# Four residual blocks on one core: loads issued at once, two taps of a depthwise convolution as diagonal matmuls, new orders

**Profile.** How to read it: one execution, slowest core, us unless ns; L and a number is a source line. 1 busy time by engine, 2 the same in 40 slices (tenths; PEclk the granted TensorE clock), 3 DMA queues, 4 the chain that set the end, 5 groups by cost and what they waited for, 6 DMA issues and landing times. The chain is left out here.

```text
span 210.6 us, 3260 instructions
## 1 busy us (share of the span) xinstructions
PE 175.1 (83%) x860; PEld 121.0 (57%) x860; DVE 174.3 (83%) x440; ACT 121.6 (58%) x267; POOL 86.0 (41%) x172
## 2 busy tenths in 40 slices
PE   2895299888978999999899988899898998978262
PEld 1551273644643588489688556759595685943120
DVE  5594378275899798978999999999799998988992
ACT  3253036877889997947848959242657544245510
POOL 7626014144164315334657486765315457202000
PEclk9999755998899999999999999999999999999757
DMA  5349500010000101001000010010000010101002
GB/s 159 113 48 229 124 12 12 3 27 19 6 14 14 25 3 25 2 3 25 2 3 12 0 37 3 0 39 26 15 0 3 0 37 0 42 0 37 0 0 75
DMA packets 8273, 6.29 MB, mean 30 GB/s; under 512 B 6080, under 2 KB 6848, under 8 KB 8160
## 3 DMA queue, kind: packets, MB, share of 16 engines
q1 hardware_dynamic: 8256, 6.09, 11.9%
HBM read 2.94 MB, written 1.57 MB: 21 GB/s over the span
## 5 line engine op out<-in xcount | busy, mean ns | idle before, releaser
L480 PE MATMUL bank<-xw,bumps 128*128 128x192 f32 x256 | 44.7, 328 | 0.0
L480 PEld LDWEIGHTS bank<-xw,bumps 128*128 128x128 f32 x256 | 41.8, 190 | 3.8 <-issue 3.5
L1085 POOL TENSOR_TENSOR msq<-moments 96x2 f32<-96x2 f32 x24 | 6.8, 281 | 43.7 <-DVE moments L1270 43.7
L1096 POOL TENSOR_TENSOR ln_rstd<-ln_var,weights 128x4 f32<-128x4 f32 x8 | 8.9, 1111 | 29.9 <-ACT squared L786 29.9
L1481 DVE SCALAR_TENSOR_TENSOR bank<-above,weights,bank 112x512 f32<-112x512 f32 x24 | 18.0, 751 | 0.7
L1132 POOL TENSOR_TENSOR xw<-x_pix,weights 128x384 f32<-128x384 f32 x16 | 16.0, 1026 | 6.3 <-ACT x_pix L847 6.3
L1481 DVE SCALAR_TENSOR_TENSOR bank<-below,weights,bank 112x512 f32<-112x512 f32 x24 | 18.0, 751 | 0.5
L1256 DVE BATCH_NORM_STATS2 stats<-x 96x6 f32<-96x256 f32 x48 | 17.7, 410 | 0.2
L1089 POOL TENSOR_TENSOR rstd<-gvar,weights 96x2 f32<-96x2 f32 x24 | 16.7, 696 | 1.9
L517 PE MATMUL bank<-prod,weights 128*128 128x512 f32 x16 | 9.8, 699 | 7.0 <-DVE prod L1487 7.0
L393 PEld LDWEIGHTS bank<-weights,v_hs 96*128 96x128 f32 x64 | 9.6, 228 | 6.3 <-issue 4.5
(11 more groups left out here) (171 smaller groups left out, 450.8 us busy)
## 6 DMA issues: line engine op xcount, KB each, us to landing
out_channels<-x_out SPq DMA_DIRECT2D x8, 192.0 KB, 2.1
x_all<-x_channels SPq DMA_DIRECT2D x1, 768.0 KB, 8.6
weights<-weights_packed SPq DMA_DIRECT2D x1, 709.0 KB, 8.9
lines<-strip SPq DMA_DIRECT2D x4, 128.0 KB, 3.9
x_all<-x_channels SPq DMA_DIRECT2D x2, 192.0 KB, 3.9
x_all<-x_channels SPq DMA_DIRECT2D x1, 384.0 KB, 5.2
weights<-weights_packed SPq DMA_DIRECT2D x1, 338.0 KB, 4.6
seq<-gu_col SPq DMA_DIRECT2D x8, 32.0 KB, 2.0
```

The costliest lines, as they stand in the source:

```text
L480: last = mm(p_conv[co][:, 0:NP * C], bumps[:, n, q:q + P8, :].rearrange("p a b -> p (a b)"), xw[j % 2][:, n, ci, :, :].rearrange("p a b -> ...
L1096: tt(ln_rstd[:, :], ln_var[:, :], w("mhalf")[:, 0:2 * NP], ALU.pow).then_inc(s["ln_rstd_done"], 1)
```

**Starting point.**

| what | value |
|---|---|
| median of 3 runs | 211.67 us (211.45 to 212.18) |
| the profiled execution's own time | 212.42 us |
| its span, first to last instruction | 210.6 us |
| busy: PE, DVE, ACT, POOL | 175.1, 174.3, 121.6, 86.0 us |

**Task.**

```python
x = x + L0(_gn(x))   # four linear scans (rows, columns, both directions) and a gate from a LayerNorm MLP
x = x + L1(_gn(x))   # max over four shifted differences, 1x1 convolution, BatchNorm, GELU
x = x + L2(_gn(x))   # depthwise 11x11 convolution, its kernels made from 4 bumps
x = x + L3(_gn(x))   # 1x1, 8x8 FFT filter, depthwise 3x3, gelu(x1) * x2, 1x1
```

```python
t = conv(t, w_dw, depthwise, 3x3, 'SAME')
x1, x2 = t[:, :48], t[:, 48:]
g = gelu(x1) * x2
return einsum('bchw,oc->bohw', g, w_out)
```

**Change tried.** Loads: the late weights and the rest of x are issued before the wait for the strip.

```diff
             load_x(2, 4, "x_third")
+            load_weights("late", None)
+            load_x(4, PAIRS, "x_rest")
             sp.wait_ge(s["strip_done"], 1)
...
-                    sp.dma_start(lines[:, m, half, :], rows).then_inc(s["lines_loaded"], 16)
-            load_weights("late", None)
+                    sp.dma_start(lines[:, m, half, :], rows).then_inc(s[f"lines_{m}{half}"], 16)
...
             to_blocks(0)
-            load_x_rest()
             from_blocks(0)
```

The strip on DVE: what needs the powers up to 8 first, then the last seven powers straight from PSUM (toeplitz then waits for each of the four transfers by itself):

```diff
             powers(4)
-            powers(8)
+            link(tt(strip[:, 15, :], w("id32", 0, 32)[:, 0:S], w("id32", 0, 32)[:, S:2 * S], ALU.add))
+            ts(strip[:, 15, :], strip[:, 15, :], 2.0, None, ALU.mult)
+            dve.wait_ge(s["powers_done"], 8)
+            tt(strip[:, 16:24, :], pw_a[:, 0:8, 0:S], pw_a[:, 0:8, S:2 * S], ALU.add)
+            tt(strip[:, 14:6:-1, :], pw_a[:, 0:8, 0:S], pw_a[:, 0:8, S:2 * S], ALU.add)
+            dve.wait_ge(s["setup_pe"], got + 1)
+            last_powers = bank[4][0:32, 0:7 * 32].rearrange("p (a b) -> p a b", a=7)
+            copy(pw_b[:, 0:7, 0:S], last_powers[:, :, S:2 * S]).then_inc(s["powers_done"], 1)
             dve.wait_ge(s["powers_done"], 9)
-            tt(strip[:, 16:31, :], pw_a[:, :, 0:S], pw_a[:, :, S:2 * S], ALU.add)
-            tt(strip[:, 14::-1, :], pw_a[:, :, 0:S], pw_a[:, :, S:2 * S], ALU.add)
...
+            tt(strip[:, 24:31, :], last_powers[:, :, 0:S], pw_b[:, 0:7, 0:S], ALU.add)
+            tt(strip[:, 6::-1, :], last_powers[:, :, 0:S], pw_b[:, 0:7, 0:S], ALU.add).then_inc(s["strip_done"], 1)
```

```diff
-DVE_TAPS = 8
-ORDER_OF_TAPS = (3, 5, 0, 1, 2, 6, 7, 8)
+DVE_TAPS = 7
+PE_TAPS = (4, 3)
+ORDER_OF_TAPS = (5, 0, 1, 2, 6, 7, 8)
...
+            def tap_products(j):
+                if j == 0:
+                    pe.wait_ge(s["diagonals_ready"], 1)
+                pe.wait_ge(s["centre_done"], j + 1)
+                for i, t in enumerate(PE_TAPS):
+                    last = mm(p_taps[j % 2][0:CP, :], diagonals[:, i, :], tap_view(j, t), start=i == 0,
+                              stop=i == len(PE_TAPS) - 1)
+                last.then_inc(s["first_tap_done"], 1)
...
-                f(p_taps[j % 2][0:CP, :], p_taps[j % 2][0:CP, :], ACT.Copy, scale=w("wdw", 0, CP)[:, 4:5]
-                  ).then_inc(s["first_tap_done"], 1)
+            def tap_diagonals():
...
+                    last = f(diagonals[:, i, :], w("ident", 0, CP)[:, 0:CP], ACT.Copy,
+                             scale=w("wdw", 0, CP)[:, t:t + 1])
```

```diff
-            keep_clock(2)
             first_norm_means(2, 4)
-            keep_clock(1)
+            spread_filter()
             scan(0)
             layer_norm_products(1)
             project(1)
-            keep_clock(1)
-            spread_filter()
             keep_clock(1)
             transpose_h1(0)
             change0(0)
             layer_norm_products(2)
             project(2)
+            keep_clock(1)
             scan(1)
```

More of the change, by code:

```diff
@@ L540, in _ @@
             powers(2)
+            keep_clock_short(160)
+            powers(3)
+            keep_clock_short(64)
             pe.wait_ge(s["weights_in"], 16)
@@ L614, in _ @@
             transpose_convolved(1, 0)
-            project(7)
             gate_product(4)
             change0(5)
+            project(7)
             transpose_h1(5)
             block1_centre(3)
+            gate_product(5)
+            norm_means(3, 0)
+            scan(6)
             convolve(0, 1)
-            norm_means(3, 0)
-            gate_product(5)
-            scan(6)
             norm_means(2, 2)
+            mix_channels3(0)
             block1_maxima(3)
@@ L878, in pad_filtered @@
                   ).then_inc(s["centre_done"], 1)
-                f(p_taps[j % 2][0:CP, :], p_taps[j % 2][0:CP, :], ACT.Copy, scale=w("wdw", 0, CP)[:, 4:5]
-                  ).then_inc(s["first_tap_done"], 1)
+            def tap_diagonals():
+                act.wait_ge(s["weights_middle"], 16)
+                act.wait_ge(s["weights_late"], 16)
+                for i, t in enumerate(PE_TAPS):
+                    last = f(diagonals[:, i, :], w("ident", 0, CP)[:, 0:CP], ACT.Copy,
+                             scale=w("wdw", 0, CP)[:, t:t + 1])
+                last.then_inc(s["diagonals_ready"], 1)
             def shift_filtered(j):
@@ L910, in _ @@
             normalise0(3)
+            gelu_h1(1)
             order_rows(2)
@@ L1585, in bump_tables @@
                     last = stt(ay[:, n, :], aya[:, n, :], nrinv[:, n:n + 1], w("oney"), ALU.mult, ALU.add)
-                link(last)
+                last.then_inc(s["axes_ready"], 1)
+            def bump_tables():
+                graw = xw[0][:, :, :, :, :].rearrange("p a b c d -> p (a b c d)").rearrange(
+                    "p (a b c) -> p a b c", a=NPT, b=WIN)
+                dve.wait_ge(s["axes_ready"], 1)
                 for n in range(NPT):
@@ L1599, in _ @@
             first_norm_statistics(2, 4)
+            toeplitz()
             layer_norm_h1(0)
-            toeplitz()
             first_norm_moments(2, 4)
+            bump_axes()
+            keep_filter()
+            copy_states(0)
+            add_h1_bias(0)
             bump_tables()
@@ L1701, in _ @@
-            norm_statistics(1, 4)
-            add_block1(3)
+            norm_moments(3, 0)
+            max_vertical(3)
+            max_neighbours(3)
+            gate0(4)
+            add_v0(6)
+            norm_moments(2, 2)
+            add_block0(4)
+            norm_statistics(1, 4)
+            place_row_states(6)
+            add_block1(3)
+            gated_inputs(7)
+            order_rows(7)
             gate0(5)
             norm_squares(1, 4)
-            add_block0(5)
+            copy_v2_pixels(2)
@@ L1706, in _ @@
+            filter_spectrum(0)
+            norm_statistics(2, 3)
+            add_block2(1)
+            weigh_pixels(1, 2)
+            weigh_pixels(2, 2)
+            norm_moments(1, 4)
+            weigh_pixels(0, 2)
+            norm_statistics(3, 1)
             norm_statistics(1, 5)
+            tap3(0, 0)
             norm_squares(1, 5)
[L1708 to L1712 removed]
@@ L1787, in _ @@
-            max_horizontal(6)
+            norm_statistics(3, 3)
+            norm_statistics(1, 7)
+            norm_squares(3, 3)
+            gate3(2)
+            norm_squares(1, 7)
+            max_horizontal(6)
+            norm_moments(3, 3)
+            max_vertical_pairs(6)
+            add_block3(1)
+            copy_convolved(1, 4)
             max_vertical(6)
-            weigh_pixels(0, 5)
             max_neighbours(6)
             norm_moments(1, 7)
+            weigh_pixels(1, 5)
```

454 lines of the change are left out of this document (205 added, 249 removed).

**Forecast.** Bounds: DMA, then TensorE at low clock in the start, VectorE for most, a chain at the end. Start -6.7, VectorE +2.0, waits -1.0, end +0.5 sum to -5.2 us: 206.5 us, range 201.5 to 212.5.

**After the run.** Faster: a run takes 2.5% less time than it did.

The changed kernel takes 206.78 us (median) beside 211.93 us of the kernel before on the same chip: ratio 0.9749, 95% interval 0.9713 to 0.9786. The forecast was 206.5 us, faster. The profiled execution has a span of 204.5 us (before 210.6). The total is what was forecast; its terms are not, and the experiments show that the new orders take time back, of which the taps on TensorE return only a part. Some executions run in a slower state, at a lower granted clock: times in the experiments are medians of the others (206.68 us for the changed kernel), and against the others of the kernel before beside them (210.55 us) the ratios of runs 1, 2 and 4 in the table are 0.967, 1.011 and 1.044.

What follows compares the result with a forecast made beforehand.

Steps and rivals of the forecast that it cites:

- Loads and strip: Start: early loads and an earlier strip bring the scan of pair 0 to 19.0 from 24.83, 5.8 us won.
- they land at about 18.5: Start: the lines, 4.3 us at 118 GB/s, land behind the early loads, which were taken as done at 14.5.
- TensorE after the scan: Between the scans of pairs 0 and 1: TensorE's queue has fewer fillers, 0.9 us won, bounds 0 and 2.5.
- VectorE's middle: From block 0's addition for pair 1 to 195: taps and moved operations lose 2.0 us, waits win 1.0.
- 5.4 off: Middle: VectorE loses one of eight taps a pair, 0.78 us each, seven pairs before 195, 5.4 us less.
- 7.4 on: Middle: operations moved to VectorE, counted and priced by their durations, add 7.4 us.
- 1.0 of waits won: Middle: lighter POOL and ScalarE shorten VectorE's waits, 1.0 us won, bounds 5 won and 7.7 lost.
- TensorE's net work of 7.7 us: Middle: 12.0 us of tap matmuls less 4.3 us of fillers, on an engine with 12.6 us idle.
- The end: Last pair: tap products add 1.3 us, one tap less saves 0.78; 0.5 us lost, 1.9 more at low clock.
- TensorE as the bound: Rival, middle: all 7.7 us of TensorE's net work show in VectorE's waits, giving 214.2 us; chance 0.12.
- The low level did last: Rival, clock stays low: low level lasts 6 us after 40, costing 3 us more, giving 209.5 us; chance 0.10.
- the prediction's own signs of being wrong: Scan after 21; over 5 us of VectorE waits for TensorE; clock under 1.00 long after 45; end over 1 us longer.

Runs made afterwards that it cites:

- run 1: Kernel before with only the late weights and the rest of x issued ahead of the wait for the strip: 203.59 us, ratio 0.9589.
- run 2: Changed kernel with late weights back behind the lines and rest of x behind the first gu_row: 212.80 us, ratio 1.0004 to the kernel before.
- run 4: Changed kernel with a third tap as a diagonal product on TensorE and six taps on VectorE: 219.81 us, ratio 1.0315 to the kernel before.
- run 9: Changed kernel with fillers ahead of the last two output products and three ahead of the scan of pair 0: 206.49 us, ratio 0.9813.
- run 6: Kernel before with seven fillers in place of one ahead of the scan of pair 0, no load moved: 208.49 us, ratio 0.9874.
- run 8: Kernel before with the two early loads and without the three fillers ahead of the scan of pair 0: 204.88 us, ratio 0.9739.
- run 3: Changed kernel with its orders but no taps on TensorE, eight on VectorE, ScalarE scaling again: 211.72 us, ratio 1.0059 to the kernel before.
- run 5: Kernel before with the two early loads and two taps a pair on TensorE, all other orders old: 215.99 us, ratio 1.0256.
- run 11: Kernel before with early loads and two TensorE taps, their products directly behind the matmuls from the spectrum: 220.92 us, ratio 1.0522.
- run 7: Changed kernel with four fillers ahead of pair 6's output product and three in place of one ahead of pair 7's: 206.06 us, ratio 0.9813.
- run 10: Kernel before with the two early loads and the strip in two parts, a semaphore per line transfer, other orders old: 202.26 us, ratio 0.9593.

**Why the prediction was right, and where it was not.**

**Loads and strip: the mechanism right, the gain a little short.** The scan was put at 19.0 and came at 17.91. The strip was done and the lines issued at 9.69 (10.6 forecast). The step that was too careful is "they land at about 18.5", behind the loads: the last copy into toep ended at 17.29. (Its terms, 14.5 and 4.3, add up to 18.8.) The page's DMA issues of the changed kernel (count, KB each, us from issue to landing) show both:

```profile
x_all<-x_channels SPq DMA_DIRECT2D x1, 768.0 KB, 11.6
...
lines<-strip SPq DMA_DIRECT2D x4, 128.0 KB, 5.6
```

The rest of x, issued at 4.01, landed at 15.6, 1.1 us after the 14.5 that was taken; the lines took 5.6 us from their issue and came in with it rather than after it. That these loads carry the gain is shown by runs 1 and 2.

**TensorE after the scan: mis-sized.** "Of 2.5 less and up to 2.1 more on that queue I take 0.9 us won." It was 3.7: from the scan to add_block0(1) 27.7 us in place of 31.5. The stretch up to change0(0) fell from 11.3 to 8.9, nearly the whole 2.5 of the bound: TensorE was at the low level in both kernels, where a filler lasts 2.07 us, and the filler added behind project(2) ran at the full level (1.02 us at 29.52). By run 9 VectorE's queue ends that stretch at almost the same time, so the filler that left is not shown to have set it alone. Another 1.66 us came between the scan of pair 1 and the addition, where the low stretch at 51 to 54 of the kernel before did not return. Its timeline has there:

```profile
50.88 1.92 PE L439 MATMUL bank<-v_hs,weights 128*128 128x512 f32 x2
```

The same product lasts 1.10 us at 26.84 in the changed kernel. The prediction asked only whether the low clock would last longer. By add_block0(1) the level was worth 4.9 us in run 6 and 2.4 in run 8.

**VectorE's middle: the sum was near, each term off.** Forecast was 5.4 off, 7.4 on, 1.0 of waits won: 1.0 lost. It was 2.9 by that cut, 3.7 for the same work. The count of moved operations was right, but they were priced by their durations, and run 3 shows some 5.4 us for them. The taps took 4.7 off. So VectorE's work grew by 0.7 us rather than by 2.0. A row of the changed kernel's timeline tells why the moved operations cost less:

```profile
77.56 1.02 DVE L1446 TENSOR_TENSOR xw<-x_pix,weights 128x384 f32<-128x384 f32 x2
```

Two weighings of 0.548 us each take 1.02 us: the second starts 0.47 us after the first, before that has ended. Taps in a row, each waiting for the one before, do cost their durations: two last 1.55 us, one 0.75. (Many of the seven that left stood between other instructions; they came to 4.7 us, not 5.4.) The Trainium skill, "Vector Engine (DVE) Microarchitecture Reference" (section "Measured stream behaviour on trn2"), gives 1.04 ns per column and some 75 ns per instruction after overlap, by which a weighing of 384 columns is estimated at 0.475 us; the trace agrees.

The waits went the other way: 1.0 us won was forecast, VectorE's idle time rose by 3.0, and its waits for TensorE's results by 3.9. This is the step that was wrong: the prediction tied new waits to TensorE's net work of 7.7 us (6.5 came), and run 3, which has none of that work, has 6.2 of the 7.5 us of waits and as much idle time. So they come with the new orders. The products did fit into TensorE's idle time in those orders; in the old ones they did not (runs 5 and 11), since each stands ahead of something else in a fixed queue.

**The end: mis-sized.** 0.5 us was forecast, 1.66 came. Of it 0.75 is the tap of pair 6 that the cut moved into this stretch. 0.95 is the low clock, which was named as a further 1.9, and run 7 gives it back. The products cost next to nothing here: VectorE was still at pair 6's taps for most of them, waited 0.84 us, and has one tap less.

**The rivals.** TensorE as the bound did not come in the changed kernel, but VectorE waits for its results by far longer one tap further (run 4, 15.2 us) and without the new orders (runs 5 and 11). The low level did last in the start, to 24.5, and lifting it from the scan won nothing (run 9). Two of the prediction's own signs of being wrong came: VectorE waited more than 5 us for TensorE's results, and the end became longer by more than 1 us. So it was by luck that the forecast of 206.5 was met, by two errors of opposite sign, 3.95 us more were won in the start than forecast (10.65 against 6.7) and 3.1 more lost behind it (1.9 in the middle, 1.2 at the end), which leaves 0.9 between the measured sum of -6.1 and the forecast's -5.2. Who reads the total alone would take the new orders for harmless. In the terms of run 10, which has the early loads and the strip but not the rest, the new orders and the taps cost 1.5 us in the start, 3.2 in the middle and 0.7 at the end.

Open is whether some order exists in which two taps on TensorE beat run 10; in the change's orders they win 5 us of the 9.5 that these cost, in those of runs 5 and 11 they lose. Which of the many moved calls, or of the fillers that left with them, costs the 9.5 us was not taken apart.

**What to carry over.**

When a change has several parts, run each alone: here one of them (two loads issued earlier) gave more than the sum, and the part with the most code, the new orders, took time back. Whether work moved off the bounding engine pays depends on the place that it gets in the other engine's queue: here the same two taps lost 12 us in one order and won 5 in another. Measure the orders without the moved work too, or their waits will be put down to it. Price independent element-wise instructions by the spacing of their starts and dependent ones by their durations.

**What had not been expected of the hardware.**

The granted clock of a stretch can read 1.00 while the matmuls in it take the time of the low level: 0.66 us for a scan pair at 17.91 in the changed kernel, 0.33 in run 9 and 0.43 in run 1. TensorE's matmuls ran at the low level early in both kernels (eight of them in 2.03 and 2.05 us at 12 us) and came to the full level behind a row of fillers where there was one. Fillers in a wait of TensorE were worth 2.4 us at add_block0(1) (run 8) and 2.6 us of the whole (run 6), though each is work for nothing; in run 9 the same fillers were worth nothing, because another engine ended the stretch.
